# Payload-row scatters issued one at a time, and 18 instead of 12 places for tile rows and results

### What does this kernel compute?

```python
def _L1_ffn_ref(hidden_states, wqkv, w1, w2):
    q, k, v = jnp.split(hidden_states @ wqkv.T, 3, axis=-1)
    attn = jax.nn.softmax(q[..., :, None] * k[..., None, :], axis=-1)
    logits = jnp.einsum('bsej,bsj->bse', attn, v).reshape(-1, E)
    top_logits, idx = jax.lax.top_k(logits, 2)
    scores = jax.nn.softmax(top_logits, axis=-1)
    x_rep = x[jnp.repeat(jnp.arange(N), 2)]
    for e in range(E):
        a, g = jnp.split(x_rep @ w1[e].T, 2, axis=-1)
        he = jax.nn.silu(a) * g @ w2[e].T
        out = out + jnp.where((expert_ids == e)[:, None], he, 0)
    return (out * scores.reshape(-1, 1)).reshape(N, 2, h).sum(axis=1)

x = x + tanh(g_xattn[0]) * _L0_xattn_ref(ctx, layernorm(x), W_b)
x = x + tanh(g_ffn[0])   * _L0_ffn_ref(layernorm(x), ...)
x = x + tanh(g_xattn[1]) * _L1_xattn_ref(layernorm(x), ctx, ctx, mask, ...)
x = x + tanh(g_ffn[1])   * _L1_ffn_ref(layernorm(x), wqkv, w1, w2)
```

### What was edited?

GpSimd waits, ahead of every payload scatter of a batch but the first, until the one before has landed. The ring has 18 places; `mpay`, `my` and the semaphores `e_load` and `e_scat` grow with it, and the places behind them in the shared space move.

```diff
-    XRING = 12
+    XRING = 18
...
                 for j in range(TB):
                     for k in range(2):
                         t = b * TB + j
+
+                        if 2 * j + k:
+                            pool.wait_ge(rows_sent[b % 2], 32 * TB * (b // 2) + 16 * (2 * j + k))
                         pool.indirect_dma_start(tbl, bass.IndirectOffsetOnAxis(ap=slot[:, k, t:t + 1], axis=0),
                                                 pay[:, b % 2, k, j, :], None).then_inc(rows_sent[b % 2], 16)
```

### What does the profiler show before the change?

How to read it: one execution, slowest core, us unless ns; L and a number is a source line. 1 busy time by engine, 2 the same in 40 slices (tenths; PEclk the granted TensorE clock), 3 DMA queues, 4 the chain that set the end, 5 groups by cost and what they waited for, 6 DMA issues and landing times.

```text
span 365.3 us, 6357 instructions
## 1 busy us (share of the span) xinstructions
PE 266.0 (73%) x2091; PEld 185.5 (51%) x2091; DVE 213.9 (59%) x727; ACT 126.2 (35%) x286; POOL 114.0 (31%) x248
## 2 busy tenths in 40 slices
PE   7767645638586989979975978296859879899900
PEld 7666511025242333435432435296849869899800
DVE  5995965887852342371666288866585635454424
ACT  4343165442221234322233335131424335444400
POOL 4033309104710000030005607227417754444510
PEclk9996955556997999996999899566998999999965
DMA  7100004996600000000000101853551498682036
GB/s 215 39 2 0 1 6 147 346 358 203 160 3 0 0 2 0 2 0 2 2 0 8 60 0 51 262 185 94 196 187 58 135 348 264 196 232 68 22 115 230
DMA packets 31342, 38.34 MB, mean 105 GB/s; under 512 B 8606, under 2 KB 22421, under 8 KB 31311
## 3 DMA queue, kind: packets, MB, share of 16 engines
q1 hardware_dynamic: 26400, 23.59, 21.5%
q0 software_dynamic: 4160, 13.98, 10.9%
q10 hardware_dynamic: 751, 0.38, 0.4%
HBM read 22.76 MB, written 15.47 MB: 105 GB/s over the span
## 4 chain that ended last, share of the span: by engine, by line
PE 45%; DVE 28%; ACT 7%; issue 6%; DMA 6%; POOL 5%; SPq 2%; POOLq 0%; DVEq 0%; ACTq 0%
PE wide L1005 13%; PE bank L1014 3%; DVE mC L1270 2%; PE duo L1014 2%; DMA space<-expert_out 2%; DVE st L1062 2%; PE wide L878 2%; ACT space L573 2%; PE duo L990 2%; DMA xs<-in_x 2%; DVE space L1251 2%; PE bank L899 2%; PE duo L882 2%; PE wide L882 2%; PE wide L832 1%
## 5 line engine op out<-in xcount | busy, mean ns | idle before, releaser
L1005 PE MATMUL wide<-space,w1r 128*128 128x128 f32 x468 | 63.6, 290 | 0.0
L1005 PEld LDWEIGHTS wide<-space,w1r 128*128 128x128 f32 x468 | 60.1, 206 | 0.1
L444 POOL DMA_INDIRECT expert_out<-space x39 | 38.3, 981 | 39.6 <-ACT space L651 35.9
L1449 DVE SCALAR_TENSOR_TENSOR space<-space,wide 128x384 f32<-128x384 f32 x39 | 21.6, 553 | 42.7 <-ACT space L644 42.6
L385 POOL TENSOR_SCALAR rvp<-mv 128x4 f32<-128x4 f32 x10 | 2.8, 278 | 138.4 <-DVE mv L1065 138.0
L433 POOL DMA_INDIRECT expert_rows<-pay,slot x32 | 30.9, 967 | 31.4 <-DVE slot L1381 21.9
L1270 DVE TENSOR_REDUCE mC<-wide 128x8 f32<-128x616 f32 x22 | 16.9, 793 | 22.2 <-PE duo L858 14.6
L573 ACT ACTIVATE space<-wide 103x512 f32<-103x512 f32 (+1 forms) x32 | 17.1, 602 | 33.3 <-PE wide L882 21.0
L1014 PE MATMUL bank<-w_s,space 128*128 x120 | 18.0, 288 | 8.2 <-DVE space L1453 8.2
L644 ACT ACTIVATE space<-wide 128x384 f32<-128x384 f32 x39 | 19.1, 491 | 12.4 <-PE wide L1005 10.5
L1453 DVE TENSOR_TENSOR space<-space,wide 128x384 f32<-128x384 f32 x39 | 21.6, 554 | 1.6 <-PE wide L1005 0.3
(11 more groups left out here) (248 smaller groups left out, 552.9 us busy)
## 6 DMA issues: line engine op xcount, KB each, us to landing
w1r<-in_w1T SPq DMA_DIRECT2D x39, 352.0 KB, 4.2
expert_rows<-blank POOLq DMA_DIRECT2D x2, 3240.0 KB, 17.1
expert_rows<-blank POOLq DMA_DIRECT2D x1, 2808.0 KB, 27.7
space<-expert_rows SPq DMA_DIRECT2D x39, 72.0 KB, 3.9
space<-expert_out SPq DMA_DIRECT2D x8, 256.0 KB, 3.3
xs<-in_x SPq DMA_DIRECT2D x4, 256.0 KB, 4.4
w_s<-in_w2T SPq DMA_DIRECT2D x2, 512.0 KB, 5.0
out<-xs SPq DMA_DIRECT2D x4, 256.0 KB, 3.3
```

The source lines that it names most:

```text
L444: pool.indirect_dma_start(planes, bass.IndirectOffsetOnAxis(ap=mpay[:, i % XRING, D:D + 1].bitcast(I32), axis=0), my[:, i % XRING, :], Non ...
L1005: ins = pe.matmul(wide[:, 2 * (i % 2) + g, c * P:(c + 1) * P], w1r[:, i % RING, g * F + F0[c]:g * F + F0[c] + P], mhT[:, i % 2, :])
L1449: link(dve.scalar_tensor_tensor(out=msil[:, i % 2], in0=mth[:, i % 2], scalar=1.0, in1=wide[:, 2 * (i % 2), 0:NF * P].rearrange("p (c t) - ...
```

### What were the times without the change?

| what | us |
|---|---|
| time, median of 3 runs (lowest to highest) | 371.98 (368.06 to 373.98) |
| the profiled execution: its time, its span | 367.1, 365.3 |
| TensorE busy | 266.0 (73%) |
| VectorE busy | 213.9 (59%) |
| GpSimd busy | 114.0 (31%) |
| 32 scatters of payload rows (line 433), GpSimd busy | 30.9 |
| 39 scatters of results (line 444), GpSimd busy | 38.3 |
| load of a tile's rows, issue to landing, median | 3.9 |
| load of tile 16's rows starts | 284.65 |
| load of tile 17's rows starts | 290.76 |

### What was expected?

The prediction took the end to be set by a chain through the routed rows: GpSimd's scatters, SyncE's row loads, TensorE's expert tiles. Tile 17's 7.6 us delay added to 371.98 gave 379.6 us; forecast 379.5, between 374 and 385.

### Did it help?

The kernel now needs 3.0% more time.

The changed kernel took 382.17 us (median of 10 runs, 379.37 to 387.51) against 369.99 us (median of 10 runs): ratio 1.0305, 95% interval 1.0258 to 1.0353, so 11.3 us of 370 more. The ratio leaves out the executions of both kernels that lie more than 1.5% above the fastest, a slower state that either falls into; the medians have them in and lie 12.2 us apart. The profiled execution has a span of 381.7 us against 365.3. Of these 16.4 us, 3.2 are there before the first tile: batch 1's first scatter starts at 222.54 instead of 219.31, and 2.0 of them already at the first layer norm (25.37 against 23.39). Stretches are therefore counted from batch 1's first scatter: from there to the end of the span it is 13.2 us more.

The account below looks back on a forecast made before the run.

Parts of the forecast that it names:

- the main mechanism: GpSimd's payload scatters: waiting for each landing adds 1.31 us per interval, seven waits adding 9.2 us to a batch's last landing.
- the interval between undisturbed scatters: GpSimd's payload scatters: 2.3 us landing plus some 0.27 us to begin, about 2.57 us instead of 1.26.
- batch 0 hides its delay and batch 1 cannot: First stage: batch 0's last scatter starts near 217, before batch 1's at 219.31; batch 1's last landing moves 230.4 to 239.6.
- the delay of the first tile reaches the end: First tile moves 6.5 to 7 us; VectorE's routing of batches 2 and 3, behind expert products, moves their places as far.
- all seven intervals of a batch were given the undisturbed length: Batch 3's scatters: the last lands 7 x 2.57 + 2.3 us after their start, near 299.3.
- The forecast's own sum for tile 17: Last stage on TensorE: batch 3's last landing near 299.3, then a row load; tile 17 near 303.3 against 295.75, 7.6 us later.
- the 279 of the forecast: GpSimd: batch 3's scatters start near 279 us instead of 272.15, as VectorE's places for it move with the first tile.
- a load of 3.5 to 4.5: SyncE's row load after batch 3's last landing: tile 17 waits 3.5 to 4.5 us for it.
- Batch 2's delay should just be covered by tiles already loaded: Middle stage: batch 2's later rows should just be covered by tiles already loaded; no time added in the sum.
- the 18 places keep the queue of result scatters from adding to it: Result scatters queue up behind batch 3, but 18 places let loads and results run on, so the queue adds nothing.
- The way to no slowdown that the prediction named: Last tiles, held by 12 places: releasing them, with shorter loads, gives back 4 us, ending at about 375.5 us.

### Why was the prediction right, and where it was too small?

The table of routed rows is worked off in 39 tiles, each of one expert: tiles 0 to 8 when the rows of token batches 0 and 1 have landed in it, 9 to 16 when those of batch 2 have, 17 to 38 when those of batch 3 have. GpSimd sends each batch in eight scatters; a place is the buffer of one tile's rows and results.

The forecast was 7.6 us slower, 379.5 us, with slower by over 2% put at 0.51; the kernel came out at 382.17 us, 11.3 us slower by the ratio. The direction and the main mechanism held. That the time itself lies only 2.7 us off is in part luck: the forecast was added to a median of three runs, 371.98 us, where ten gave 369.99.

**The main cause.** Waiting for each payload scatter to land turns a stream of scatters, one each 1.26 us, into a chain of round trips of 2.3 us each plus 0.27 us until GpSimd starts the next. The rows of a batch are complete 12 to 14 us later behind its first scatter (first to last start 21.1 us in batch 1 and 23.1 us in batch 3, against 8.8), and SyncE may load no tile before. The position of tile 17 behind batch 1's first scatter shows where it adds up; from tile 17 to the end of the span these kernels take nearly the same, 69.6 to 71.4 us:

| kernel | tile 17 starts, us behind | ratio of the time |
|---|---|---|
| before: 12 places, no waits | 76.4 | 1 |
| 18 places alone | 74.3 | 0.9923 |
| 18 places, waits in batch 3 | 75.2 | 1.0066 |
| 18 places, waits in batches 0 and 1 | 81.9 | 1.0219 |
| 18 places, waits in batches 0, 1 and 3 | 84.3 | 1.0198 |
| the change: 18 places, waits in all four | 88.2 | 1.0305 |
| the waits in all four, 12 places | 98.0 | 1.055 |

So the waits of batches 0 and 1 cost 7.6 us, those of batch 3 then 2.4 and those of batch 2 then 3.9, and the places give back 2.1: in sum 11.8 us, beside a measured 11.3. The parts depend on each other: batch 3's waits alone cost 0.8 us, as its rows then had some 7 us to spare before SyncE had the numbers of the last stage. The traces are single executions, and counted from batch 0's first scatter the four parts are 6.9, 2.7, 4.4 and 1.0 us, so each is good to about 1 us. The timed ratios with the waits in batches 0 and 1 and with those in 0, 1 and 3 overlap, and do not tell the 2.4 us of batch 3 apart by themselves.

**Right: the interval between undisturbed scatters.** It was put at 2.57 us from the landing and the start of a released engine; the rows show 2.52 to 2.65. The Trainium skill, "DMA: Bandwidth & Descriptors", in its section "Anatomy of one DMA — SWDGE (gpsimd) path", fits one such transfer with 2.0 us and its bytes over 436 GB/s, and says that most of the fixed part is the wait for the write to be confirmed. By that rule the 72 KB of one scatter would be an estimated 2.2 us; the trace has 2.3, so it agrees for the undisturbed scatters.

**Right: batch 0 hides its delay and batch 1 cannot, and the delay of the first tile reaches the end.** Batch 0 hides it only just: batch 1's places were ready 2.4 us after GpSimd was free in the changed kernel, and 0.7 us before that in the one without waits in batch 2. Tile 0 was forecast 6.5 to 7 us later and was 8.0 later, counted from batch 1's first scatter (25.6 against 17.6 us). Two errors offset each other in this. Its row load began 11.2 us later where 8 had been forecast. And the load landed in 1.92 us instead of 5.12, with the DMA engines 30% busy instead of 100% as the weights were in, which gave back 3.2 us where 1 to 1.5 had been put.

**Wrong: all seven intervals of a batch were given the undisturbed length.** One of the seven lasts 4.90 us in batch 1 and one 5.20 us in batch 2, and two last 4.93 and 4.42 us in batch 3. The one of batch 1 lies where SyncE sends four weight loads of 352 KB, with the DMA engines 80% busy. With these loads moved behind the scatters, the engines were 8% busy in the same stretch, there was no such interval, and batch 1 took 18.1 us from first to last start instead of 21.1: the other 3.0 us came from the weights. The time as a whole did not fall by that, since the weights and the rows of the first tiles then came later. Batch 3 took 23.1 us where seven times 2.57 are 18.0: 5.1 us were missing in the sum there. Before, a slow landing (3.2 us at most) held up no other scatter, as they went out every 1.26 us all the same. Whether every slow landing has such loads beside it is open: in batch 0 one interval lasted 4.15 to 4.46 us in four kernels with these waits, with no weight load near it and the engines 8 and 9% busy in the two stretches measured.

**The forecast's own sum for tile 17.** It had tile 17 at 303.3; the trace has 310.78 - 3.23 = 307.6, once the later start of batch 1 is taken off. Batch 3's first scatter came 1.1 us later than the 279 of the forecast, its seven intervals took 5.1 us more, and from the last landing to tile 17 it took 2.05 us where a load of 3.5 to 4.5 had been put, 2.0 us less. So the shorter load covered part of the miss, by luck. The start near 279 was luck too: VectorE's places, from which it was worked out, moved by 4.9 us and not by 6.5 to 7, and GpSimd was late for them.

**Wrong: "Batch 2's delay should just be covered by tiles already loaded".** TensorE idled 2.58 us before tile 9. And, not in the forecast at all, GpSimd's own program order passed the delay on: batch 2's scatters lasted until 280.4 us, the results of tiles 2 and 3 went next, and batch 3's scatters began at 283.30, though VectorE had its places (the row numbers) ready at about 280.0. Without batch 2's waits tile 17 came 3.9 us sooner and the kernel took 1.0198 instead of 1.0305 of the time before. The forecast looked at who waits for the rows, not at what stands behind the scatters on the engine that now waits.

**Right: the 18 places keep the queue of result scatters from adding to it.** With the waits and 12 places tile 16's load had to wait for the result of tile 4, TensorE idled 9.74 us, and the ratio was 1.055. The way to no slowdown that the prediction named, that the places give back 4 us, is real but smaller: about 2 us in the trace of the places alone, 1 to 4 by its timed runs.

### What carries over to other kernels?

A wait for the landing inside a loop of small transfers costs the landing and the restart of the engine less the issue interval (here 2.3 + 0.27 - 1.26 = 1.3 us), once for each of them, and some 2 us more where weight loads held the engines; size it by the landing beside such traffic, not by the median. After that, follow the program order of the engine that now waits: work behind it is delayed even when nobody needs the transfers yet. And a deeper ring that is worth little in a kernel as it stands can be worth much once another change makes its releases late: here 1 to 4 us became 9.

### What did the runs show of the hardware that was not expected?

The first tile behind a wait of some microseconds ran at a lower clock. Busy times by stretch as above (length, TensorE's products, its weight loads, VectorE, ScalarE, GpSimd; the granted clock is the third number from the end), the first tile of the last stage in the changed kernel, and then in the kernel before:

```profile
311.00:314.60 3.60, 3.14 (x16) 3.10 (x16) 0.56 (x1) 1.05 (x3) 2.68 (x4) 0.53 0.86 252
314.60:318.00 3.40, 3.40 (x33) 3.40 (x32) 1.66 (x3) 1.79 (x5) 2.49 (x4) 1.00 1.02 354
```

```profile
295.30:299.00 3.70, 2.06 (x15) 1.77 (x15) 0.80 (x2) 1.41 (x4) 2.74 (x3) 1.00 1.06 393
```

After 3.83 us in which TensorE waited, the granted clock was 0.53 of 2.4 GHz over the tile's first 3.6 us, most of it at the 1.2 GHz level, and then 1.00; before, where the wait was 0.49 us, it stayed at 1.00. In the kernel without waits in batch 2 it was 0.52 over as long a stretch, behind a wait of 4.62 us. The first twelve products of tile 17 took 1.40 us in the kernel before and take 2.57 us here, and no term of the sum had it. But little of these 1.2 us is left at the third tile of the stage. Before, TensorE waited 0.73 us ahead of that tile, and in the changed kernel it does not (the line is of the kernel before):

```profile
298.94 0.30 PE L990 MATMUL duo<-ident,space 128*128 128x128 f32 x1 [0.73 <-issue]
```

The third tile starts 3.58 us behind tile 17 here, 3.19 us in the kernel before and 3.48 us with the places alone, which did not wait ahead of tile 17: 0.1 to 0.4 us are left. From tile 17 to the end of the span the three take 70.9, 69.6 and 71.4 us, so no cost of the lower clock to the whole is shown.
